# A causal mask written into the score banks by ScalarE and VectorE instead of added by TensorE

## The chip, the cores and the metric

The kernel runs on one core of a Trainium2 chip. The time is that of the device for one launch, in microseconds (us). TensorE multiplies matrices into PSUM, VectorE and ScalarE read and write PSUM and SBUF, GpSimd works on SBUF, SyncE issues the DMAs. Each engine works through its own list of instructions in order; semaphores tie the lists together.

## The reference

64 images of 3 x 224 x 224 are cut into 196 patches of 16 x 16 and embedded into 256 features; 32 text rows follow, so an image has S = 228 rows. Then come one attention block and one feed-forward block, each behind a layer norm and with a residual:

```python
h = patches @ W_embed + b_embed + pos_embed          # 196 rows, then 32 rows of txt
x = layernorm(h)
q, k, v = x @ Wq.T, x @ Wk.T, x @ Wv.T               # 16 heads of 16
scores = where(row < column, -inf, q @ k.T / 4)      # causal
h = h + softmax(scores) @ v @ Wo.T + bo
x = layernorm(h)
h = h + ternary(gelu(ternary(x, w_up)), w_down)      # 1024 hidden; rms-normalised input, weights -1, 0, 1
```

## The kernel before, in words

**Tiling.** Two images are one pair; there are 32 pairs. The rows of an image are two blocks of R = 114. A pair passes through four stages in four consecutive steps (`steps`, `step(t, hs)` in every engine's list): in step t pair t is embedded, normalised and turned into queries and keys (stage A); pair t-1 gets its values, its row scores and the maxima of its rows (B); pair t-2 its column scores, exponentials and weighted values (C); pair t-3 the output projection, the up product, gelu and down product (D). Steps 3 to 31 hold all four stages. Most products are done in parts: a high part and a low remainder of an operand are multiplied separately.

**Rounds.** A step has six rounds k = 0 to 5. Each round has, on TensorE, `scores_rows` (row scores: queries as the stationary operand, keys moving), then dense work, then `weighted_values`, then `scores_columns` (column scores: keys stationary, queries moving), then more dense work up to the next round. Both kinds of scores use the same four PSUM banks (`score`, four blocks of R columns in each, "slots"), one bank for each head of a group of four. So they alternate: the row scores of a round are read by VectorE, which takes maxima over them (`maxima_unit`, L983 to L988); the column scores are read by ScalarE (`exponential`, L681), which writes `pr`; GpSimd zeroes the masked half of the diagonal blocks of `pr` (`causal`, L1228). The maxima are transposed (`maxima_rows`, L542) and put into the queries (L997) before the column scores of the same image, so that the exponentials stay in range. `scores_rows` waits until the exponential has emptied the banks, `scores_columns` until the maxima have (`score_emptied`, L205).

**The mask.** A row's maximum may only be over the columns up to its own. After the row scores, 16 more matmuls a round (`cmask` moving, `idm` stationary, in the loop over `j` and `i` of `scores_rows`) add -1e30 above the diagonal of three blocks, in rounds 1 and 4 of two blocks.

**Order of the dense work.** The three `dense` banks are taken in turn by the list `DENSE` (L43): an item uses bank (index mod 3), and `emptied` (L185) makes it wait until the item that used the bank last has been read. The order on TensorE is written out by hand in `step` (L545); what stands behind the column scores runs while ScalarE computes the exponential, what stands behind the row scores runs while VectorE takes the maxima. ScalarE, VectorE and GpSimd have lists of their own with the same rounds. Parts that the text below speaks of: `embed` (18 matmuls for each half of the features, in six pieces of three), `values`, `projection`, `up` and its `gelu`, VectorE's remainders `gelu_lo` (L955), `down` (four parts for each block), `to_columns` (transposes "xt" and "x2t"), `queries` (L706) and `odd_keys` (L712) of ScalarE, which empty the query and key products, `hidden_columns` (L756), `value_rows` (L723), `context_hi` (L739), `unscaled` (L750, weighted values to SBUF, from where SyncE's `repack` sends them on by DMA).

Of the kernel before, what the change touches and what calls it, by code (L numbers as in the profile page):

```python
# [32 lines left out]
ROWS = [[(0, 1, 0), (1, 0, 2), (0, 0, 3)], [(1, 1, 0), (2, 1, 2)], [(3, 1, 0), (3, 0, 2), (2, 0, 3)]]  # L33
COLUMNS = [[(0, 0, 2), (0, 1, 1), (1, 1, 0)], [(1, 0, 0), (2, 0, 2)], [(3, 0, 2), (3, 1, 1), (2, 1, 0)]]
# [4 lines left out]
RMS_EPS = 1e-8  # L39
NEG = -1e30  # L40


DENSE = [("o", 0), ("o", 1), ("v", 0), ("emb", 0), ("x2t", 0), ("x2t", 1), ("spare", 0), ("up", 0), ("up", 1),  # L43
         ("up", 2), ("up", 3), ("up", 4), ("up", 5), ("up", 6), ("up", 7), ("mt", 0), ("emb", 1), ("ht", 0),
         ("ht", 1), ("v", 1), ("dn", 0), ("ss", 0), ("dn", 1), ("xt", 0), ("xt", 1), ("qk", 0), ("qk", 1),
# [18 lines left out]
def build(nc, x, txt, w_embed, b_embed, pos, wqkvo, bo, w_upT, w_downT, out):  # L64
    with ExitStack() as ctx:
# [3 lines left out]
        def sem(name):  # L69
# [5 lines left out]
        cmask = sb("cmask", [128, R + 96], BF16)  # L75
        onesb = sb("onesb", [128, 2], BF16)
# [78 lines left out]
                                        "ct", "x2t", "gelu", "sq", "w", "xn", "xn2"]}  # L155
# [3 lines left out]
                                        "mv2", "den2", "sc2", "nb2", "x2t", "gl", "accl", "ss", "fin", "w", "we", "wa", "tsum", "tbound", "tbelow", "tern"]}  # L159
# [41 lines left out]
        def values_of(t, k):  # L201

            return (t - 2, k + 1) if k < 5 else (t - 1, 0)

# [113 lines left out]
        def _(eng):  # L318
# [142 lines left out]
            def scores_columns(pair, q, emptied_by):  # L461
# [9 lines left out]
                for r, kb, slot in COLUMNS[third]:  # L471
                    m, par = divmod(r, 2)
                    c0 = b * S + kb * R
                    for i in range(4):
                        last = mm(score[0:R, i, slot * R:(slot + 2 - kb) * R], km[quad(i), buf, m, par, c0:c0 + R],
                                  qm[quad(i), par, buf, m, c0:b * S + S], start=True, stop=True,
                                  skip_group_check=True)
                last.then_inc(pe["st"], 1)

            def scores_rows(t, u, k):  # L480
# [7 lines left out]
                eng.wait_ge(*score_emptied(t, k, False))  # L488
                for r, qb, slot in ROWS[third]:
                    m, par = divmod(r, 2)  # L490
                    c0 = b * S + qb * R
                    for i in range(4):
                        mm(score[0:R, i, slot * R:(slot + 1 + qb) * R], qm[quad(i), par, 1 - u, m, c0:c0 + R],
                           km[quad(i), 1 - u, m, par, b * S:c0 + R], start=True, stop=False,
                           skip_group_check=True)
                every = 2 if third == 1 else 1
                n = 4 - every
                for j in range(4):
                    for i in range(4):
                        o = score[0:R, i, 0:4 * R].rearrange("p (x w) -> p x w", w=R)[:, 1:4:every, 32 * j:R]  # L500
                        above = cmask[quad(i), 96:96 + R - 32 * j].rearrange("p (o w) -> p o w", o=1)
                        last = mm(o, idm[quad(i), 96 - 32 * j:96 - 32 * j + R], above.broadcast_to([32, n, R - 32 * j]),
                                  start=False, stop=True, skip_group_check=True)
# [41 lines left out]
            def step(t, hs):  # L545
                u = hs % 2
                A, Bm, Cc, Dd = live(t), live(t - 1), live(t - 2), live(t - 3)
                for k in range(ROUNDS):
# [4 lines left out]
                    if A and k == 1:  # L553
                        embed(t, 0, 2, 4)
# [6 lines left out]
                    if Bm and k == 3:  # L561
                        values(t - 1, 1)
# [3 lines left out]
                    if Dd and k == 4:  # L566
                        down(t - 3, 0, 3)
                        sum_squares(t - 3)
                        down(t - 3, 1, 0)
                        down(t - 3, 1, 1)  # L570
# [6 lines left out]
                    if A and k == 0:  # L577
                        embed(t, 0, 0, 2)
                    if A and k == 1:
                        embed(t, 0, 4, 6)  # L580
                    if Dd and k == 1:
                        eng.wait_ge(a["xn2"], count(4, t - 3, 4))
                        to_columns(t - 3, "x2t", 0, xn)
                        to_columns(t - 3, "x2t", 1, xn)
                    if Bm and k == 2:
# [3 lines left out]
                    if Dd and k == 3:  # L589
                        for part in range(3):  # L590
                            down(t - 3, 0, part)
                    if Dd and k == 4:
                        down(t - 3, 1, 2)
                        down(t - 3, 1, 3)
# [765 lines left out]
```

## Time and profile before

| | |
|---|---|
| median of 3 runs | 1846.22 us (1843.19 to 1848.84) |
| profiled execution | 1847.57 us, span 1845.8 us |
| busy in the span | TensorE 1774.3, VectorE 1383.2, ScalarE 1197.8, GpSimd 880.2 us |
| mean granted clock of TensorE | 0.984 |

The span is the time from the first to the last instruction of the profiled execution; the rest of its time lies around it. In all rows times are microseconds from the start of the span unless marked ns. PE is TensorE, PEld its weight loads, DVE VectorE, ACT ScalarE, POOL GpSimd. `out<-in` names the tiles; 114x1824 is partitions by elements. A busy engine isn't necessarily at its peak: matmuls overlap, and their ends are modelled.

### The profile page before, as it was taken

The page shows a single profiled execution, that of the slowest core. Times are in us where ns is not written, and L with a number is a line of the kernel's source. Part 1 is how long each engine was busy: PE and PEld are TensorE (multiplying, and loading weights), DVE is VectorE, ACT ScalarE, POOL GpSimd, SP SyncE. Part 2 cuts the span into 40 slices and gives each one's busy share as a digit, 9 for nine tenths or more (in the row PEclk, how much of TensorE's full clock was granted, in tenths as well). Part 3 has the DMA queues.
Part 4 walks back from the last instruction along what each step waited for, and adds up shares of the span by engine and source line. Part 5 has one row for each costly group of instructions (what it writes and reads, how often), then busy time and mean ns, then how long its engine had stood idle before and what let it go on. Part 6 is the DMA issues. An engine that isn't in the chain of part 4 may idle for free.

```text
span 1845.8 us, 55213 instructions
## 1 busy us (share of the span) xinstructions
PE 1774.3 (96%) x23170; PEld 1477.1 (80%) x23170; DVE 1383.2 (75%) x2498; ACT 1197.8 (65%) x1728; POOL 880.2 (48%) x711
## 2 busy tenths in 40 slices
PE   5789999999999999999999999999999999999876
PEld 4678888888888888888888888888888888888755
DVE  5677777787777778777778777778777777877755
ACT  3357666667676666766666767666677666676643
POOL 2235454455544455545455545445554445554424
PEclk8899999999999999999999999999999999999988
DMA  5111011111011111101111101111101111100010
GB/s 177 30 46 49 19 52 51 55 51 51 20 49 51 55 52 50 37 32 51 54 55 50 52 17 52 51 55 51 51 23 45 51 55 53 50 27 16 24 32 22
DMA packets 64943, 85.97 MB, mean 47 GB/s; under 512 B 14306, under 2 KB 55750, under 8 KB 64440
## 3 DMA queue, kind: packets, MB, share of 16 engines
q1 hardware_dynamic: 64696, 82.44, 14.4%
q8 instruction: 184, 3.01, 0.7%
q14 instruction: 63, 0.52, 0.1%
HBM read 45.03 MB, written 14.94 MB: 32 GB/s over the span
## 4 chain that ended last, share of the span: by engine, by line
PE 91%; DVE 3%; issue 2%; DMA 1%; ACT 1%; POOL 1%; SPq 1%; POOLq 0%; DVEq 0%; ACTq 0%
PE dense L320 53%; PE score L320 23%; PE pvps L320 9%; PE dense L368 2%; PE dense L357 2%; PE dense L542 2%; DMA h<-txt 1%; ACT pr L681 1%; POOL acc L1247 0%; SPq L286 0%; DVE mx L983 0%; DMA km<-w_embed 0%; DVE st L968 0%; DVE mx L988 0%; DMA cxraw<-cxraw 0%
## 5 line engine op out<-in xcount | busy, mean ns | idle before, releaser
L1228 POOL TENSOR_SCALAR_AFFINE_SELECT pr<-pr 114x1368 f32<-114x1368 f32 x190 | 248.9, 1310 | 343.2 <-ACT pr L681 342.8
L681 ACT ACTIVATE pr<-score 114x1824 f32<-114x1824 f32 x190 | 321.5, 1692 | 76.9 <-PE score L320 76.6
L1247 POOL TENSOR_TENSOR acc<-acc,sq 128x456 f32<-128x456 f32 x190 | 240.5, 1266 | 23.7 <-POOL acc L1247 1.3
L983 DVE TENSOR_REDUCE mx<-score 114x4 f32<-114x912 f32 x192 | 211.9, 1104 | 46.1 <-PE score L320 46.0
L955 DVE TENSOR_TENSOR gl<-g 128x456 f16<-128x456 f32 x256 | 226.2, 931 | 19.0 <-ACT g L690 15.4
L320 PE MATMUL dense<-wdn,g 128*114 128x256 bf16 x992 | 228.4, 278 | 1.5 <-ACT g L690 1.1
L320 PE MATMUL dense<-wdn,gl 128*114 128x256 bf16 x992 | 223.2, 273 | 0.0
L320 PE MATMUL score<-qm,km 32*114 32x228 f32 (+1 forms) x4096 | 202.4, 322 | 15.5 <-DVE mx L985 7.4
L750 ACT ACTIVATE cxraw<-pvps 128x456 f32<-128x456 f32 x128 | 70.4, 550 | 224.7 <-PE pvps L320 223.0
L320 PE MATMUL score<-km,qm 32*114 32x228 f32 (+1 forms) x4096 | 202.7, 323 | 7.7 <-ACT pr L681 7.6
L320 PEld LDWEIGHTS score<-qm,km 32*114 32x114 f32 x4096 | 156.7, 173 | 60.5 <-issue 51.2
L320 PEld LDWEIGHTS score<-km,qm 32*114 32x114 f32 x4096 | 156.0, 174 | 44.5 <-issue 24.6
L320 PE MATMUL pvps<-pr,vp 114*32 114x228 f32 x4048 | 176.4, 315 | 1.9 <-POOL pr L1228 1.4
L1259 POOL TENSOR_TENSOR pw<-ve,exps 114x8 f32<-114x8 f32 x32 | 53.1, 1661 | 239.6 <-DVE ve L1140 239.6
L320 PEld LDWEIGHTS pvps<-pr,vp 114*32 114x32 f32 x4048 | 111.4, 110 | 57.9 <-issue 15.1
L690 ACT ACTIVATE g<-dense 128x456 f32<-128x456 f32 x256 | 141.3, 552 | 23.6 <-PE dense L320 23.2
L320 PE MATMUL dense<-pT_hi,we_hi 128*128 128x392 f32 x384 | 141.9, 370 | 9.9 <-DVE we_lo L892 9.9
L320 PE MATMUL dense<-xT_hi,wup 128*128 128x456 f16 x512 | 141.6, 359 | 3.5 <-DVE xT_lo L935 3.5
L698 ACT ACTIVATE sq<-g 128x456 f32<-128x456 f32 x256 | 141.9, 582 | 3.2 <-POOL acc L1247 3.2
L320 PE MATMUL dense<-xT_lo,wup 128*128 128x456 f16 x512 | 141.2, 358 | 0.0
L988 DVE TENSOR_REDUCE mx<-score 114x8 f32<-114x912 f32 x128 | 140.6, 1099 | 0.0
L320 PEld LDWEIGHTS dense<-wdn,g 128*114 128x114 bf16 x992 | 131.0, 132 | 9.6 <-ACT g L690 1.5
(141 smaller groups left out, 4161.6 us busy)
## 6 DMA issues: line engine op xcount, KB each, us to landing
xin<-x SPq DMA_DIRECT2D x64, 588.0 KB, 5.0
cxraw<-cxraw SPq DMA_DIRECT2D x512, 28.5 KB, 1.8
out<-h SPq DMA_DIRECT2D x64, 228.0 KB
rs<-cxraw SPq DMA_DIRECT2D x256, 28.5 KB, 1.8
h<-txt SPq DMA_DIRECT2D x32, 64.0 KB, 3.6
km<-wqkvo SPq DMA_DIRECT2D x1, 1024.0 KB, 11.6
h<-w_upT SPq DMA_DIRECT2D x1, 1024.0 KB, 12.1
km<-w_embed SPq DMA_DIRECT2D x1, 768.0 KB, 5.2
```

Source lines behind the costliest of these rows:

```text
L320: return nc.tensor.matmul(*args, **kw)
L357: last = nc.tensor.transpose(ps[0:w, b * D + m * 128:b * D + m * 128 + 128], hT[:, m, c0:c0 + w], ident[:])
L681: act(probs(pair, q), score[0:R, :, 0:4 * R], ACT.Exp, scale=float(HD) ** -0.5).then_inc(a["exp"], 1)
L690: act(g[:, m], bank_of("up", m)[:, 0:T2], ACT.Gelu).then_inc(a["gelu"], 1)
L698: act(sq[:, m % 4], g[:, m], ACT.Square).then_inc(a["sq"], 1)
L750: act(raw[:, k % 2].rearrange("p y s -> p (y s)"), pvps[:, 0:T2], ACT.Copy).then_inc(a["raw"], 1)
L955: tt(gl[:, m], g[:, m], hi_view(g[:, m]), ALU.subtract).then_inc(v["gl"], 1)
L983: nc.vector.tensor_reduce(mx[:, m, 1, x:128:32], score[0:R, :, 0:2 * R], AX.X, ALU.max)
L988: nc.vector.tensor_reduce(mx[:, third // 2, 0].rearrange("p (i y d) -> p i y d", i=4, y=2)[:, :, :, 0], score[0:R, :, 2 * R:4 * R].rearran ...
L1228: nc.gpsimd.affine_select(out=blocks, in_=blocks, compare_op=ALU.is_ge, fill=0.0, base=0, pattern=[[0, 4], [0, n], [1, R]], channel_multip ...
L1247: tt(acc[:], sq[:, 0] if m == 1 else acc[:], sq[:, m % 4], ALU.add).then_inc(p["acc"], 1)
L1259: tt(pw2[:], ve2[:], exps[:, 1:3], ALU.pow).then_inc(p["pw2"], 1)
```

## The change

Row scores now accumulate on a mask that is in the banks already. Behind each exponential of round k, ScalarE copies a triangle of -1e30 (`above`, bf16) into the slots of the next round's row scores that need a mask (`seed`): 3 blocks of 114 columns in each of 4 banks behind rounds 0, 1, 3 and 4, 2 blocks behind rounds 2 and 5. Behind round 1 ScalarE does two banks and VectorE the other two. `scores_rows` waits for these copies instead of the exponential and no longer sends mask matmuls; where there was no exponential in the round before (step 1 up to round 4) the mask matmuls stay. Whether a row-score matmul adds to the seed or overwrites what is there is set by the start flags of the column scores before it; the blocks are dealt to the slots anew for that, and the maxima follow. The exponential gets a bias of -40. The dense work is spread anew: the first half of the embedding goes 9 + 9 matmuls to rounds 0 and 1 (before 6 + 6 + 6), the second value product and its copy move from round 3 to round 1, the fourth part of the first down product from round 4 to round 3, one part of the second one from ahead of round 4's column scores to behind them. ScalarE's first embedding copy goes ahead of the exponential of round 1. ScalarE starts with a wait for the new mask, which GpSimd prepares.

```diff
@@ -30,19 +30,30 @@
-ROWS = [[(0, 1, 0), (1, 0, 2), (0, 0, 3)], [(1, 1, 0), (2, 1, 2)], [(3, 1, 0), (3, 0, 2), (2, 0, 3)]]
-COLUMNS = [[(0, 0, 2), (0, 1, 1), (1, 1, 0)], [(1, 0, 0), (2, 0, 2)], [(3, 0, 2), (3, 1, 1), (2, 1, 0)]]
+ROWS = [[(0, 1, 0, 2), (1, 1, 1, 2)], [(2, 1, 0, 1), (1, 0, 2, 1), (0, 0, 3, 1)], [(3, 1, 0, 1), (3, 0, 2, 1), (2, 0, 3, 1)]]
+CAUSAL = [2, 1, 1]
+COLUMNS = [[(1, 1, 0, True), (0, 0, 2, True), (0, 1, 1, False)], [(1, 0, 0, True), (2, 0, 2, True)],
+           [(2, 1, 0, True), (3, 0, 2, True), (3, 1, 1, False)]]
+SEEDS = {"act": {0: (0, 4), 1: (0, 2), 2: (0, 4), 3: (0, 4), 4: (0, 4), 5: (0, 4)}, "vector": {1: (2, 4)}}
+SHIFT = -40.0
-DENSE = [("o", 0), ("o", 1), ("v", 0), ("emb", 0), ("x2t", 0), ("x2t", 1), ("spare", 0), ("up", 0), ("up", 1),
+DENSE = [("o", 0), ("o", 1), ("v", 0), ("emb", 0), ("x2t", 0), ("x2t", 1), ("v", 1), ("up", 0), ("up", 1),
-         ("ht", 1), ("v", 1), ("dn", 0), ("ss", 0), ("dn", 1), ("xt", 0), ("xt", 1), ("qk", 0), ("qk", 1),
+         ("ht", 1), ("spare", 0), ("dn", 0), ("ss", 0), ("dn", 1), ("xt", 0), ("xt", 1), ("qk", 0), ("qk", 1),
...
@@ -73,6 +84,8 @@
+        above = sb("above", [R, R], BF16)
+        shift = sb("shift", [R, 1], F32)
...
@@ -201,6 +214,20 @@
+        def seeded(t, k):
+            return live(columns_of(t, k)[0]) and live(t if k == ROUNDS - 1 else t - 1)
+        def seeds_done(who, t, k):
+            return sum(1 for s in range(t + 1) for j in sorted(SEEDS[who]) if seeded(s, j) and (s, j) <= (t, k))
+        def seed_of(t, k, banks):
+            first = CAUSAL[(k + 1) % 3]
+            out_ = score[0:R, banks[0]:banks[1], 0:4 * R].rearrange("p i (x w) -> p i x w", w=R)[:, :, first:4]
+            shape = [R, banks[1] - banks[0], 4 - first, R]
+            return out_, above[:].rearrange("p (i x w) -> p i x w", i=1, x=1).broadcast_to(shape)
...
@@ -468,12 +495,12 @@
                 eng.wait_ge(*emptied_by)
-                for r, kb, slot in COLUMNS[third]:
+                for r, kb, slot, anew in COLUMNS[third]:
                     m, par = divmod(r, 2)
                         last = mm(score[0:R, i, slot * R:(slot + 2 - kb) * R], km[quad(i), buf, m, par, c0:c0 + R],
-                                  qm[quad(i), par, buf, m, c0:b * S + S], start=True, stop=True,
+                                  qm[quad(i), par, buf, m, c0:b * S + S], start=anew, stop=True,
                                   skip_group_check=True)
...
@@ -485,22 +512,30 @@
-                eng.wait_ge(*score_emptied(t, k, False))
-                for r, qb, slot in ROWS[third]:
+                before = (t, k - 1) if k else (t - 1, ROUNDS - 1)
+                masked = seeded(*before)
+                if masked:
+                    for who, done in (("act", a["seed"]), ("vector", v["seed"])):
+                        if before[1] in SEEDS[who]:
+                            eng.wait_ge(done, seeds_done(who, *before))
+                else:
+                    eng.wait_ge(*score_emptied(t, k, False))
+                for n, (r, qb, slot, step) in enumerate(ROWS[third]):
                     m, par = divmod(r, 2)
                     for i in range(4):
-                        mm(score[0:R, i, slot * R:(slot + 1 + qb) * R], qm[quad(i), par, 1 - u, m, c0:c0 + R],
-                           km[quad(i), 1 - u, m, par, b * S:c0 + R], start=True, stop=False,
-                           skip_group_check=True)
-                every = 2 if third == 1 else 1
-                n = 4 - every
-                for j in range(4):
-                    for i in range(4):
-                        o = score[0:R, i, 0:4 * R].rearrange("p (x w) -> p x w", w=R)[:, 1:4:every, 32 * j:R]
-                        above = cmask[quad(i), 96:96 + R - 32 * j].rearrange("p (o w) -> p o w", o=1)
-                        last = mm(o, idm[quad(i), 96 - 32 * j:96 - 32 * j + R], above.broadcast_to([32, n, R - 32 * j]),
-                                  start=False, stop=True, skip_group_check=True)
+                        o = score[0:R, i, 0:4 * R].rearrange("p (x w) -> p x w", w=R)
+                        keys = km[quad(i), 1 - u, m, par, b * S:c0 + R].rearrange("p (x w) -> p x w", w=R)
+                        last = mm(o[:, slot:slot + qb * step + 1:step], qm[quad(i), par, 1 - u, m, c0:c0 + R], keys,
+                                  start=not masked and n == 0, stop=masked, skip_group_check=True)
+                if not masked:
+                    n = 4 - CAUSAL[third]
+                    for j in range(4):
+                        for i in range(4):
+                            o = score[0:R, i, 0:4 * R].rearrange("p (x w) -> p x w", w=R)[:, CAUSAL[third]:4, 32 * j:R]
+                            over = cmask[quad(i), 96:96 + R - 32 * j].rearrange("p (o w) -> p o w", o=1)
+                            last = mm(o, idm[quad(i), 96 - 32 * j:96 - 32 * j + R], over.broadcast_to([32, n, R - 32 * j]),
+                                      start=False, stop=True, skip_group_check=True)
                 last.then_inc(pe["s"], 1)
...
@@ -551,23 +586,19 @@
                     if A and k == 1:
-                        embed(t, 0, 2, 4)
+                        embed(t, 0, 3, 6)
                     if Dd and k == 2:
                         hidden_rows(t, 1)
-                    if Bm and k == 3:
-                        values(t - 1, 1)
                     if t == 1 and k == 2:
                     if Dd and k == 4:
-                        down(t - 3, 0, 3)
                         sum_squares(t - 3)
                         down(t - 3, 1, 0)
-                        down(t - 3, 1, 1)
                     if A and k == 5:
...
@@ -575,23 +606,23 @@
                     if A and k == 0:
-                        embed(t, 0, 0, 2)
-                    if A and k == 1:
-                        embed(t, 0, 4, 6)
+                        embed(t, 0, 0, 3)
                     if Dd and k == 1:
                         to_columns(t - 3, "x2t", 1, xn)
+                    if Bm and k == 1:
+                        values(t - 1, 1)
                     if Bm and k == 2:
                     if Dd and k == 3:
-                        for part in range(3):
+                        for part in range(4):
                             down(t - 3, 0, part)
                     if Dd and k == 4:
-                        down(t - 3, 1, 2)
-                        down(t - 3, 1, 3)
+                        for part in range(1, 4):
+                            down(t - 3, 1, part)
                     if A and k == 4:
...
@@ -678,8 +709,14 @@
-                act(probs(pair, q), score[0:R, :, 0:4 * R], ACT.Exp,
+                act(probs(pair, q), score[0:R, :, 0:4 * R], ACT.Exp, bias=shift[:, 0:1],
+            def seed(t, k):
+                if k in SEEDS["act"] and seeded(t, k):
+                    pair, q = columns_of(t, k)
+                    eng.wait_ge(a["exp"], count(ROUNDS, pair, q + 1))
+                    act(*seed_of(t, k, SEEDS["act"][k]), ACT.Copy).then_inc(a["seed"], 1)
...
@@ -755,6 +792,7 @@
+            eng.wait_ge(p["w"], 9)
...
@@ -783,14 +821,14 @@
                         square(t - 3, 7)
-                    if Bm and k == 3:
-                        value_rows(t - 1, 1 - u, 1)
                     if A and k == 4:
                         normalized(h[0:R, hs], xn, rstd1[:], nb1, a["xn"], v["nb"], t)
+                    if A and k == 1:
+                        hidden_columns(t, 0)
                     if Cc and k in (0, 1, 3, 4):
...
@@ -801,15 +839,16 @@
                     exponential(*columns_of(t, k))
+                    seed(t, k)
                     if Bm and k == 0:
                         value_rows(t - 1, 1 - u, 0)
-                    if A and k == 1:
-                        hidden_columns(t, 0)
                     if Dd and k == 1:
                         hi_part("x2t", 1, xT2[0], t - 3)
+                    if Bm and k == 1:
+                        value_rows(t - 1, 1 - u, 1)
                     if Dd and k == 2:
...
@@ -868,6 +907,7 @@
+            eng.memset(shift[:], SHIFT)
...
@@ -979,15 +1019,26 @@
...
+            def seed(t, k):
+                if k in SEEDS["vector"] and seeded(t, k):
+                    pair, q = columns_of(t, k)
+                    eng.wait_ge(a["exp"], count(ROUNDS, pair, q + 1))
+                    nc.vector.tensor_copy(*seed_of(t, k, SEEDS["vector"][k])).then_inc(v["seed"], 1)
...
@@ -1066,6 +1117,7 @@
                         maxima_unit(t - 1, k)
+                    seed(t, k)
                     if t == 0 and k == 2:
...
@@ -1217,6 +1269,12 @@
+            eng.wait_ge(p["w"], 7)
+            eng.memset(above[:], 0.0).then_inc(p["w"], 1)
+            eng.wait_ge(p["w"], 8)
+            nc.gpsimd.affine_select(out=above[:], in_=above[:], compare_op=ALU.is_ge, fill=NEG, base=0,
+                                    pattern=[[-1, R]], channel_multiplier=1).then_inc(p["w"], 1)
+            eng.wait_ge(p["w"], 9)
```

## Rows read from the trace of the kernel before

**Rows 1.** The page, part 1: busy time, share of the span and number of instructions.

```profile
PE 1774.3 (96%) x23170; PEld 1477.1 (80%) x23170; DVE 1383.2 (75%) x2498; ACT 1197.8 (65%) x1728; POOL 880.2 (48%) x711
```

**Rows 2.** One step as a window: length; busy PE, PEld, DVE, ACT, POOL; clock, DMA, GB/s.

```profile
801.72:856.48 54.76, 54.76 (x725) 45.68 (x724) 42.32 (x77) 37.30 (x55) 27.70 (x23) 1.00 0.15 46
```

**Rows 3.** The chain of waits over that step: start, length, engine, tile, line, matmuls.

```profile
801.79 1.32 PE score L320 x40
...
810.93 3.24 PE dense L320 x18
...
816.51 1.42 PE dense L320 x12
...
819.23 0.98 PE score L320 x24
820.22 2.76 PE dense L320 x24
822.98 1.21 PE score L320 x32
...
832.33 1.32 PE score L320 x40
...
840.38 1.32 PE score L320 x40
...
847.01 2.67 PE dense L320 x18
849.68 1.21 PE score L320 x32
...
854.49 1.28 PE dense L320 x6
855.77 0.78 PE dense L368 x8
856.55 0.37 PE score L320
```

**Rows 4.** ScalarE: groups over six steps (busy, mean ns), then instructions in time.

```profile
L750 ACT ACTIVATE cxraw<-pvps 128x456 f32<-128x456 f32 x24 | 13.2, 550 | 42.6 <-PE pvps L320 42.2
L723 ACT ACTIVATE vp<-dense 114x512 f32<-114x512 f32 x12 | 9.1, 755 | 12.7 <-PE dense L320 12.7
...
811.89 1.70 ACT L681 ACTIVATE pr<-score 114x1824 f32<-114x1824 f32 x1
...
814.42 0.49 ACT L756 ACTIVATE hT<-dense 128x392 f32<-128x392 f32 x1
...
837.79 1.68 ACT L681 ACTIVATE pr<-score 114x1824 f32<-114x1824 f32 x1
839.37 0.58 ACT L739 ACTIVATE ct_hi<-cxraw 128x456 fp32r<-128x456 f32 x1
839.84 1.17 ACT L706 ACTIVATE qm<-dense,pmask 128x456 f32<-128x456 f32 x2
...
847.14 1.70 ACT L681 ACTIVATE pr<-score 114x1824 f32<-114x1824 f32 x1 [0.49 <-PE score L320]
```

**Rows 5.** VectorE's instructions in that step, in time.

```profile
808.78 4.28 DVE L955 TENSOR_TENSOR gl<-g 128x456 f16<-128x456 f32 x3 [0.28 <-ACT g L690]
...
816.33 1.11 DVE L983 TENSOR_REDUCE mx<-score 114x4 f32<-114x912 f32 x1
...
826.35 1.37 DVE L931 TENSOR_TENSOR pT_lo<-xin,pT_hi 128x1176 fp32r<-128x1176 f32 x1
```

**Rows 6.** Two longer gaps of TensorE: instructions in time, and windows as in rows 2.

```profile
84.12 1.05 PE L320 MATMUL score<-qm,km 32*114 32x228 f32 x24 [0.93 <-DVE mx L988]
...
1742.88 1.69 ACT L681 ACTIVATE pr<-score 114x1824 f32<-114x1824 f32 x1
...
1744.62 1.88 PE L320 MATMUL score<-km,qm 32*114 32x228 f32 x24 [2.70 <-ACT pr L681]
...
84.00:86.00 2.00, 1.74 (x30) 1.56 (x30) 2.00 (x4) 0.70 (x1) 0.00 (x0) 1.00 0.00 0
...
1744.60:1747.00 2.40, 2.38 (x40) 2.28 (x40) 2.37 (x4) 1.86 (x4) 2.12 (x2) 0.52 0.03 7
```

More of the change, by code:

```diff
@@ L154, in build @@
         a = {n: sem("a_" + n) for n in ["pix", "emb", "xt", "q", "v0", "exp", "raw", "km",
-                                        "ct", "x2t", "gelu", "sq", "w", "xn", "xn2"]}
+                                        "ct", "x2t", "gelu", "sq", "w", "xn", "xn2", "seed"]}
         v = {n: sem("v_" + n) for n in ["h", "st1", "mv1", "nb", "acc", "ve1", "ve2", "rms", "cx", "xt", "km",
                                         "max", "mq", "rs", "ones", "ct", "h2", "st2",
-                                        "mv2", "den2", "sc2", "nb2", "x2t", "gl", "accl", "ss", "fin", "w", "we", "wa", "tsum", "tbound", "tbelow", "tern"]}
+                                        "mv2", "den2", "sc2", "nb2", "x2t", "gl", "accl", "ss", "fin", "seed", "w", "we", "wa", "tsum", "tbound", "tbelow", "tern"]}
         p = {n: sem("p_" + n) for n in ["mask", "bo", "rstd1", "pw2", "acc", "accl", "ss", "w"]}
@@ L981, in maxima_unit, with two @@
                         eng.wait_ge(pe["mt"], count(2, pair, 1))
-                    m, x = (0, 0) if third == 1 else (third // 2, 16 - 8 * third)
-                    nc.vector.tensor_reduce(mx[:, m, 1, x:128:32], score[0:R, :, 0:2 * R], AX.X, ALU.max)
-                if 1 in parts and third == 1:
-                    nc.vector.tensor_reduce(mx[:, 1, 1, 16:128:32], score[0:R, :, 2 * R:4 * R], AX.X,
-                                            ALU.max).then_inc(v["max"], 1)
+                    if third == 0:
+                        nc.vector.tensor_reduce(mx[:, 0, 1, 16:128:32], two(0), AX.XY, ALU.max)
+                    else:
+                        nc.vector.tensor_reduce(mx[:, 1, 1, 32 - 16 * third:128:32], score[0:R, :, 0:2 * R], AX.X, ALU.max)
+                if 1 in parts and third == 0:
+                    nc.vector.tensor_reduce(mx[:, 0, 1, 0:128:32], two(1), AX.XY, ALU.max).then_inc(v["max"], 1)
                 elif 1 in parts:
-                    nc.vector.tensor_reduce(mx[:, third // 2, 0].rearrange("p (i y d) -> p i y d", i=4, y=2)[:, :, :, 0],
+                    nc.vector.tensor_reduce(mx[:, third - 1, 0].rearrange("p (i y d) -> p i y d", i=4, y=2)[:, :, :, 0],
                                             score[0:R, :, 2 * R:4 * R].rearrange("p i (y w) -> p i y w", y=2), AX.X,
                                             ALU.max).then_inc(v["max"], 1)
+            def two(slot):
+                return score[0:R, :, 0:4 * R].rearrange("p i (x w) -> p i x w", w=R)[:, :, slot:slot + 3:2]
+            def seed(t, k):
[3 more added lines that the diff above has]
+                    nc.vector.tensor_copy(*seed_of(t, k, SEEDS["vector"][k])).then_inc(v["seed"], 1)
             def maxima_in_queries(pair, buf, b):
```

## The prediction

> **What bounds the kernel now.** First the page's busy table: TensorE is busy for 96% of the span, the next engine for 75% [rows 1]. Then one steady step by itself: in its 54.76 us TensorE is busy all the time, at a granted clock of 1.00 (2.4 GHz), VectorE 42.3, ScalarE 37.3, GpSimd 27.7 [rows 2]. The exponentials repeat at that distance from step 3 to step 31, so 29 steps make 1588 of the 1846 us. Last the chain of waits of this step: it is a list of TensorE pieces alone [rows 3]. So whatever TensorE no longer has to do shortens the step, up to the point where it waits for somebody. The reader should see in the chain where a round begins: a score piece of 40 or 32 matmuls is the row scores with their mask matmuls; one of 24 or 16 is the column scores. I call the start of the row scores of round k R(k), and the start of the piece behind its column scores E(k). From the chain: R2 = 801.79, E3 = 820.22, R4 = 822.98, R5 = 832.33, R0 = 840.38, R1 = 849.68, E1 = 854.49, next R2 = 856.55 [rows 3]. (The chain marks a piece some 0.07 us later than the instruction rows do; distances agree.)
>
> **What goes.** In steady steps every round finds its mask written already, so all 96 mask matmuls of a step go. Row scores with masks take 1.32 us (1.21 in the two rounds that mask two blocks); as many score matmuls without a mask, the column scores, take 0.98 [rows 3]. Saving: 4 x 0.35 + 2 x 0.23 = 1.86 us a step. The first half of the embedding is cut in two parts instead of three, which saves one switch: six embedding matmuls alone take 1.28 and eighteen 3.24, 0.18 each [rows 3], so a switch is about 0.16. Reordered blocks, strided outputs and changed start flags keep the number of columns: 0 (bounds -0.1 and +0.2 a step, a guess around the 0.01 by which the score pieces of one size differ). The bias of the exponential is one more operand: 0. Together TensorE has 2.0 us a step less to do, 58 us in 29 steps if nothing new were waited for.
>
> **What comes.** Six seeds, copies of a bf16 mask into the score banks: 1368 elements a partition in rounds 0, 3 and 4, 912 in rounds 2 and 5, 684 on ScalarE and 684 on VectorE in round 1. Nothing before writes PSUM from these engines. ScalarE takes 1.70 us for 1824 elements and 0.55 for 456 [rows 4]: 0.84 ns an element and 0.17 fixed. From these, the nearest rows, I take 1.31, 0.93 and 0.74 us. The lower end is half the slope, 0.74 for 1368; the upper is the value copy, 0.755 us for 512 elements [rows 4], 1.14 ns an element, 1.73 for 1368. VectorE takes 1.37 for 1176 [rows 5]: 0.81 for 684 (ends 0.45 and 1.3). ScalarE's 37.3 us grow by 6.5, VectorE's 42.3 by 0.8: neither becomes the bound by load. What counts is the place: the next row scores now wait for the seed, the seed for the exponential, that for the column scores. The exponential starts 0.2 after E (847.14 [rows 4] against 847.01 less the 0.07) and a released matmul 0.05 after its releaser's end (1744.57 to 1744.62) [rows 6]; for a seed behind its own exponential I take 0.04 (bounds 0 and 0.2, a little to either side of that 0.05). So the next R is no earlier than E + 1.97 + seed: E + 3.28 (1368), E + 2.90 (912), E + 2.78 (round 1, where VectorE's half is ready last).
>
> **Stretch by stretch** (before, then after):
>
> *R2 to E3*, 18.43. TensorE alone would need 18.43 less two masks (0.70) and the value product, which leaves round 3 (1.42, 1.55 with its switch): 16.2. But the column scores of round 3 wait for the maxima, and VectorE starts these at 816.33, 14.6 after R2 [rows 5], behind eight gelu remainders, a reciprocal and the context, 0.8 later than the row scores were ready. The up products start 0.35 to 0.4 earlier than before, and the gelus and this backlog move forward by that at most: 14.2, then two reductions (2.12), 0.05 and 0.98: 17.35. Two other new waits hide behind it: the seed of round 2, and the transposes of round 3, whose input copy sits behind two squares and now ends 1.3 after the seed instead of after the exponential (813.59 to 814.91 [rows 4]), 0.35 late. So with masks and value product gone the maxima are late next.
>
> *E3 to R4*, 2.76: four quarters of the down product for three, 3.68, against the 3.28 needed: 3.68.
>
> *R4 to R5*, 9.35: less mask 0.23, less the quarter that moved up 0.92: 8.2. The cover of the seed is three quarters and the transposes, 2.76 + 0.8 = 3.6, so nothing waits. VectorE's context remainder waits for ScalarE's context copy, now behind a 1.31 us seed, with the bias and the maxima queued behind it; those end some 0.2 us before TensorE asks for them.
>
> *R5 to R0*, 8.05: 7.70 of TensorE. The exponential starts late already, behind the odd keys, and ends at 839.48 [rows 4], 0.83 before R0; the seed needs 1.02, so R0 comes 0.2 late: 7.9.
>
> *R0 to R1*, 9.30: mask -0.34, three embedding matmuls +0.54: 9.50. The first output projection writes the bank of the third query/key product, which ScalarE empties behind seed and context copy: 0.47 for the copy and 1.17 for the queries (839.37 to 841.01 [rows 4]), 1.54 after R0, against row scores of 0.98: +0.56. Then values and embedding (2.67 [rows 3] + 0.54 = 3.21) against 3.28: +0.07. Sum 10.1.
>
> *R1 to R2*, 6.87: R1 to E1 was 4.81 [rows 3], less mask 0.23, plus three embedding matmuls 0.54: 5.1. Then the cover: 0.78 of transposes and 1.55 of value product, 2.33, against 2.78: +0.45, 7.9. Queued behind VectorE's waiting seed is the remainder of the x2 columns, which waits for ScalarE behind the same exponential: nothing further. The embedding copy put ahead of the context copy is done while TensorE is in its weighted values.
>
> Sum: 17.35 + 3.68 + 8.2 + 7.9 + 10.1 + 7.9 = 55.1 against 54.76. TensorE gives 2.0 and waits some 2.3: 29 x 0.3 = 9 us. Steps 2 and 32 have less dense work for cover; there the exponential is waited for as it is (2.70 us at 1744.62 [rows 6]), a seed adds its length to such waits, and I take 3 us for both net of masks. ScalarE's first instruction waits for two more GpSimd operations at the start, shorter than its wait for the pixels: 0. DMA issues stay, and the repack transfers follow their raw copies. The profiled execution took 1847.6 (span 1845.8): + 12 = 1859.6; the median of the runs is 1.4 lower: 1858.
>
> **Rivals.** *Cheap seeds* (33%). At half the slope, the waits of rounds 5 and 1 and of round 0's embedding go, and 0.36 of the projection's; the maxima of round 3 stay late. The step is 54.15: 29 x -0.6 + 2 gives 1831. It decides from a seed of 1368 below about 1.0 us. For it: the covers after the change (3.21, 3.68, 3.6) lie within 0.4 of the need, so small prices flip the sign. Against it: no row of ScalarE is cheaper than 0.84 ns an element. The Trainium skill (ScalarE: Activation LUTs, Step-by-step: what each stage is for) says that ScalarE reaches PSUM faster than SBUF; no row before has such a write, and by that rule the seeds would come out shorter, on this rival's side.
> *A shorter backlog* (17%). Three of VectorE's eight gelu remainders take 1.43 us each [rows 5]; should the shift in time take 0.4 off one, R2 to E3 loses it and the step is even: 1846.
> *Backlog not moved* (11%). Seed and value copy now stand ahead of the first gelu; if the head start of the up products is lost to them, the maxima keep their 14.6: +0.4 a step, 1872. The upper end of the seed's price adds to the four exposed waits, 1.3 a step: 1897.
> *Clock* (4%). Behind a gap of 2.70 us the granted clock was 0.52 over 2.4 us; behind one of 0.93 it was 1.00 [rows 6]. The new gaps are 0.6 at most. If they lower it all the same, 2.4 us a step run at half speed: 1925. The skill's rule (TensorE: Matmul & The Clock Gate, What's actually happening) is that an idle TensorE falls to the lower of its two levels; with five gaps a step it speaks against the change.
> The forecast, 1850 to 1868, has the other 35%.
>
> **Range.** Nearer than 0.3% (5.5 us) counts as no change. Faster is the first rival, 33%; no change the second, 17%; slower the rest, 50%. The range 1822 to 1880 takes in cheap seeds to somewhat beyond their value, and the backlog that does not move; it leaves out full hiding (1790), the seed's dearest price and the clock.
>
> **What the changed profile would show.** ScalarE seeds of 1.31, 0.93 and 0.74 us; no mask matmuls after step 1; row-score pieces of 0.98; waits of TensorE for the seeds in rounds 5, 0 and 1, for the queries' copy ahead of the projection, and for the maxima in round 3; a step of 55.1. A step under 54.5, with the maxima of round 3 on time or seeds of half the length, would make it wrong.

## The result and the profile after

The changed kernel takes 1922.42 us (median of 4 runs, 1917.52 to 1923.29) against 1846.73: 1.041 times the time before, 95% interval 1.038 to 1.043. Slower was forecast, but by 12 us and not by 76; 1880 was the end of the range. The profiled execution took 1917.5, its span is 1915.8.

The page after, in the parts that answer to [rows 1]: busy time, granted clock in tenths over 40 slices, the chain of waits by engine.

```profile
PE 1733.0 (90%) x20178; PEld 1401.9 (73%) x20178; DVE 1448.5 (76%) x2530; ACT 1410.4 (74%) x1915; POOL 874.5 (46%) x713
...
PEclk8889999999999999999999999999999999999988
...
PE 41%; DVE 22%; ACT 21%; issue 14%; DMA 1%; SPq 1%; POOL 0%; ACTq 0%; DVEq 0%; POOLq 0%
```

The last of these lines as it was before the change:

```profile
PE 91%; DVE 3%; issue 2%; DMA 1%; ACT 1%; POOL 1%; SPq 1%; POOLq 0%; DVEq 0%; ACTq 0%
```

TensorE is busy 41 us less and yet the end comes 70 us later. The chain was 91% TensorE; now 43% of it stand on VectorE and ScalarE. The clock of the profiled execution is as high as before, 0.983 against 0.984; the other three runs of the changed kernel have 0.978 to 0.979 and take 4 to 6 us longer than the profiled one. One step as a window (columns as in [rows 2]):

```profile
835.80:892.71 56.91, 53.36 (x628) 43.19 (x629) 44.56 (x78) 44.13 (x61) 27.48 (x23) 1.00 0.15 45
```

And the waits of TensorE in five steps, 835.8 to 1120.3: whom it waited for, us in total, times, longest.

```profile
PE score L347 <- ACT score L719: 5.1, 15, 0.5
PE score L347 <- DVE score L1041: 3.1, 5, 0.6
PE score L347 <- DVE mx L1029: 2.6, 5, 0.5
PE dense L347 <- ACT qm L743: 2.6, 5, 0.5
PE score L347 <- DVE mx L1027: 2.3, 5, 0.5
PE dense L384 <- ACT hT L793: 2.0, 5, 0.4
```

A step is 56.91 us, 2.16 more than the 54.75 before. There are eight gaps of 0.2 to 0.6 us in it: before three row scores a ScalarE seed, before one the VectorE seed, and once each the maxima of rounds 3 and 4, the queries' copy and the embedding copy. Seven of them the forecast names, though it took those of the seed of round 2 and of the embedding copy for free. The eighth, the wait for the maxima of round 4 (L1029), it did not expect. From the first gelu table load of step 3 to that of step 32, 29 steps, the profile goes from 1587.8 to 1651.4 us, 63.6 more; 8.2 of the rest are lost before step 3's load, and 1.8 won after step 32's.

The step by the stretches of the forecast, from the starts of the score matmuls in the instruction rows:

| | before | forecast | after |
|---|---|---|---|
| R2 to E3 | 18.43 | 17.35 | 17.84 |
| E3 to R4 | 2.76 | 3.68 | 3.63 |
| R4 to R5 | 9.35 | 8.2 | 8.85 |
| R5 to R0 | 8.04 | 7.9 | 8.14 |
| R0 to R1 | 9.31 | 10.1 | 10.32 |
| R1 to R2 | 6.86 | 7.9 | 8.13 |
| step | 54.75 | 55.1 | 56.91 |

The instructions of ScalarE, VectorE, GpSimd and TensorE in time answer to [rows 4] and [rows 5]. First the context product and the maxima of round 3, then the stretch up to the column scores of round 4, last the seed of round 0 and the row scores that it releases:

```profile
849.49 1.08 DVE L984 TENSOR_TENSOR cxraw<-cxraw,rs 128x456 f32<-128x456 f32 x1
850.49 1.10 DVE L1023 TENSOR_REDUCE mx<-score 114x4 f32<-114x912 f32 x1
...
853.84 1.78 ACT L712 ACTIVATE pr<-score,shift 114x1824 f32<-114x1824 f32 x1 [1.02 <-PE score L347]
...
855.65 1.31 ACT L719 ACTIVATE score<-above 114x1368 f32<-114x1368 bf16 x1
...
856.90 0.57 ACT L776 ACTIVATE ct_hi<-cxraw 128x456 fp32r<-128x456 f32 x1
857.03 1.42 POOL L1286 TENSOR_SCALAR_AFFINE_SELECT pr<-pr 114x1368 f32<-114x1368 f32 x1
...
857.50 1.43 DVE L989 TENSOR_TENSOR ct_lo<-cxraw,ct_hi 128x456 fp32r<-128x456 f32 x1 [1.53 <-ACT ct_hi L776]
...
859.34 1.10 DVE L1025 TENSOR_REDUCE mx<-score 114x4 f32<-114x912 f32 x1
...
861.59 0.66 PE L347 MATMUL score<-qm,km 32*114 32x114 f32 x12 [0.52 <-DVE mx L1029]
...
883.12 1.32 ACT L719 ACTIVATE score<-above 114x1368 f32<-114x1368 bf16 x1
...
884.58 1.05 PE L347 MATMUL score<-km,qm 32*114 32x228 f32 x24 [0.21 <-ACT score L719]
```

The same remainder and select in the kernel before:

```profile
822.54 0.63 DVE L949 TENSOR_TENSOR ct_lo<-cxraw,ct_hi 128x456 fp32r<-128x456 f32 x1 [0.73 <-ACT ct_hi L739]
822.87 1.57 POOL L1228 TENSOR_SCALAR_AFFINE_SELECT pr<-pr 114x1368 f32<-114x1368 f32 x1
```

The seed's price is what was taken: 1.31 us, 0.03 behind its exponential. Two prices are not. The exponential takes 1.78 us with the bias operand instead of 1.70 [rows 4]. And VectorE's context remainder takes 1.43 us; it took 0.63 before. There it started 0.33 us ahead of GpSimd's select; now it starts inside the select, ends half a microsecond behind it, and the maxima of round 4 come 0.52 late for TensorE. A third thing differs: TensorE starts 0.14 us after the end of the seed of round 0 (883.12 + 1.32 to 884.58), where 0.05 was taken. It is 0.15 behind the seeds of rounds 5 and 1 and 0.05 behind the seed of round 2.

### The profile page after: what moved, and what is told of

It is laid out like the page before. It is cut to its first block, busy times and chain, and to the rows that moved or that the text cites. A ratio compares the mean times of both kernels' runs of the same rounds, so it can differ in the third digit from the quotient of the medians.

```text
span 1915.8 us, 49452 instructions
## 1 busy us (share of the span) xinstructions
PE 1733.0 (90%) x20178; PEld 1401.9 (73%) x20178; DVE 1448.5 (76%) x2530; ACT 1410.4 (74%) x1915; POOL 874.5 (46%) x713
## 4 chain that ended last, share of the span: by engine, by line
PE 41%; DVE 22%; ACT 21%; issue 14%; DMA 1%; SPq 1%; POOL 0%; ACTq 0%; DVEq 0%; POOLq 0%
PE dense L347 23%; PE score L347 13%; ACT pr L712 12%; DVE gl L995 6%; PE pvps L347 4%; DVE rs L981 3%; ACT score L719 2%; DVE qm L1048 2%; DVE mx L1029 2%; ACT qm L743 2%; DVE mx L1027 2%; DVE mx L1025 2%; ACT sq L735 2%; ACT ct_hi L776 2%; ACT g L727 1%
## 5 line engine op out<-in xcount | busy, mean ns | idle before, releaser
L712 ACT ACTIVATE pr<-score,shift 114x1824 f32<-114x1824 f32 x190 | 338.6, 1782 | 99.2 <-PE score L347 98.9
L1286 POOL TENSOR_SCALAR_AFFINE_SELECT pr<-pr 114x1368 f32<-114x1368 f32 x190 | 244.3, 1286 | 362.7 <-ACT pr L712 362.7
L347 PE MATMUL score<-qm,km 32*114 32x114 f32 (+1 forms) x4096 | 204.2, 325 | 44.8 <-DVE mx L1029 27.4
L347 PEld LDWEIGHTS score<-km,qm 32*114 32x114 f32 x4096 | 158.0, 173 | 107.2 <-issue 63.6
L719 ACT ACTIVATE score<-above 114x1368 f32<-114x1368 bf16 (+1 forms) x187 | 204.8, 1095 | 5.9
L1025 DVE TENSOR_REDUCE mx<-score 114x4 f32<-114x912 f32 x128 | 141.0, 1101 | 32.8 <-PE score L347 32.8
L1029 DVE TENSOR_REDUCE mx<-score 114x8 f32<-114x912 f32 x128 | 140.6, 1098 | 0.0
```

The lines of the kernel that those rows point to most:

```text
L347: return nc.tensor.matmul(*args, **kw)
L712: act(probs(pair, q), score[0:R, :, 0:4 * R], ACT.Exp, bias=shift[:, 0:1], scale=float(HD) ** -0.5).then_inc(a["exp"], 1)
L719: act(*seed_of(t, k, SEEDS["act"][k]), ACT.Copy).then_inc(a["seed"], 1)
L1025: nc.vector.tensor_reduce(mx[:, 1, 1, 32 - 16 * third:128:32], score[0:R, :, 0:2 * R], AX.X, ALU.max)
L1029: nc.vector.tensor_reduce(mx[:, third - 1, 0].rearrange("p (i y d) -> p i y d", i=4, y=2)[:, :, :, 0], score[0:R, :, 2 * R:4 * R].rearrang ...
L1286: nc.gpsimd.affine_select(out=blocks, in_=blocks, compare_op=ALU.is_ge, fill=0.0, base=0, pattern=[[0, 4], [0, n], [1, R]], channel_multip ...
```

## The experiments

Steps and stretches are read as above; e5, e6 and e9 to e11 are one run each, and their steps are read to 0.05. All start from the changed kernel unless said otherwise.

**e1: no bias on the exponential.**

```diff
-                act(probs(pair, q), score[0:R, :, 0:4 * R], ACT.Exp, bias=shift[:, 0:1],
+                act(probs(pair, q), score[0:R, :, 0:4 * R], ACT.Exp,
```

> The changed kernel with the exponential as before (no bias operand). Theory 1, the added operand lengthens the exponential from 1.69 to 1.78 us, and in four or five rounds of a step the exponential stands in the chain that sets the next row scores: exponential back at 1.69, step 56.9 less 0.36 to 0.45, so 56.5, total about 1909. Rival: the 0.09 us is taken up by waits on VectorE, step stays at 56.9.

1908.29 us, step 56.56. The operand costs 0.35 a step: 0.08 to 0.10 in each stretch but E3 to R4 and R4 to R5. Theory 1 holds.

**e2: no seeds and no mask matmuls, in the new spread** (nor the bias; VectorE's seed goes likewise).

```diff
-                    for who, done in (("act", a["seed"]), ("vector", v["seed"])):
-                        if before[1] in SEEDS[who]:
-                            eng.wait_ge(done, seeds_done(who, *before))
+                    eng.wait_ge(*score_emptied(t, k, False))
...
-                if k in SEEDS["act"] and seeded(t, k):
+                if False:
```

> The changed kernel without any mask in steady steps: neither seeds nor mask matmuls, row scores wait for the exponential again, no bias; the causal mask of the maxima is left out of the computation. The dense work is spread as in the changed kernel. Theory 1, the loss is the seeds in the chain and what they delay on ScalarE and VectorE: step 54.1 (TensorE 52.7 and VectorE's backlog before round 3's maxima), total about 1830. Rival, the new spread of the dense work costs by itself: step stays above 55.5, total above 1870.

1824.18 us (ratio 0.988, 0.985 to 0.991), step 53.95, of which R2 to E3 17.39: the forecast without seeds, and within 0.04 the 17.35 that it gave to VectorE's backlog. So TensorE's saving and that backlog were sized rightly. Against e1 the six seeds cost 2.6 us a step; the forecast had 1.2 for them. TensorE is busy 52.90 us in this step and waits 1.05, all of it for the maxima of round 3. The changed kernel, with the same matmuls, has 53.36 booked as busy, so that of the 58 us of work that the forecast takes away the busy table shows 41.

**e3: the new spread with the old mask matmuls.**

```diff
-            return live(columns_of(t, k)[0]) and live(t if k == ROUNDS - 1 else t - 1)
+            return k in () and live(columns_of(t, k)[0]) and live(t if k == ROUNDS - 1 else t - 1)
```

> The changed kernel with the mask matmuls of the kernel before in every round, no seeds, no bias: the new spread of the dense work alone. Theory 1: the step of the free mask plus 1.86 us of mask matmuls, less some 0.5 that hides behind VectorE's backlog: 55.0 to 55.9, total 1855 to 1880. Rival, the spread is neutral: 54.8, total 1847.

(without bias) 1872.53 us, ratio 1.014 (1.011 to 1.017), step 55.51. The spread alone costs 0.76 a step: with the value product gone from round 3 TensorE stands before its column scores until the maxima are there. The chain of this kernel over R2 to E3 (start, us, what) is off TensorE for all of the backlog:

```profile
878.27 2.22 DVE gl L995 x2
880.49 0.46 issue
880.95 1.60 DVE gl L995
882.54 1.20 DVE qm L1048 x2
883.75 1.50 DVE rs L981
...
886.83 1.11 DVE mx L1027
887.95 0.04 issue
887.99 1.05 PE score L347 x24
```

**e4: the seeds with the old spread.**

```diff
-                        embed(t, 0, 3, 6)
+                        embed(t, 0, 2, 4)
...
+                    if Bm and k == 3:
+                        values(t - 1, 1)
...
-                        for part in range(4):
+                        for part in range(3):
```

(and the other moves undone)

> The seeds with the dense work spread as before: the mask alone. Theory 1, each seed is paid where the dense work behind the column scores is shorter than 3.4 us (rounds 0, 1, 3 and 4), so R0 to R1 10.2, R1 to R2 7.5, R2 to E3 18.6, E3 to R4 3.4, R4 to R5 9.8, R5 to R0 8.1: step 57.6, total about 1940. Rival, the new spread brought nothing: 56.9 or less.

1966.07 us (two runs, 10 us apart), ratio 1.065 (1.058 to 1.072), step 58.40 against 57.6 expected: R2 to E3 took 19.06 where 18.6 was expected, E3 to R4 3.38, R4 to R5 9.84, R5 to R0 8.23, R0 to R1 10.31, R1 to R2 7.58. The rival falls: with seeds the new spread is worth 1.5 us a step, without them it costs 0.3 (e7) to 0.8 (e3). In R2 to E3 TensorE waits 0.25 us for the x2 remainder, 0.53 for the seed of round 2 and 0.41 for the embedding copy, none of which it does in the kernel before; which of them the 18.6 had left out is open.

**e5: GpSimd's select shortened in one round of six** (on e1).

```diff
+                if gi == 5:
+                    blocks = blocks[:, 0:1, 0:1]
                 nc.gpsimd.affine_select(out=blocks, in_=blocks, compare_op=ALU.is_ge, fill=0.0, base=0,
-                                        pattern=[[0, 4], [0, n], [1, R]], channel_multiplier=-1).then_inc(p["mask"], 1)
+                                        pattern=[[0, 1 if gi == 5 else 4], [0, 1 if gi == 5 else n], [1, R]],
+                                        channel_multiplier=-1).then_inc(p["mask"], 1)
```

> e1_no_bias with GpSimd's zeroing of the masked exponentials cut to one block of one bank in one of six rounds (the one whose exponential is taken in round 3), so the causal mask is left out of part of the probabilities. Theory 1, VectorE's context remainder (1.43 us in the changed kernel, 0.63 before) waits for the GpSimd select beside it, and the maxima behind it are then late for the column scores of round 4: remainder back at 0.63, R4 to R5 from 8.86 to about 8.35, step 56.0, total about 1893. Rival, it is late only because ScalarE's copy is late: nothing changes, step 56.55, total 1908.

**e6: the context copy ahead of the seed in round 3** (on e1).

```diff
                     exponential(*columns_of(t, k))
+                    if Cc and k == 3:
+                        context_hi(t - 2, 0)
                     seed(t, k)
...
-                    if Cc and k == 3:
-                        context_hi(t - 2, 0)
```

> e1_no_bias with ScalarE's context copy of round 3 ahead of the seed instead of behind it. Theory 1, the seed's 1.31 us ahead of this copy is what makes the maxima of round 4 late: copy and remainder 1.3 us earlier, R4 0.1 later (seed behind a 0.47 us copy), R4 to R5 from 8.86 to 8.2 to 8.3, step 56.0 to 56.1, total about 1894. Rival, the remainder runs into the GpSimd select wherever it is put: step stays at 56.5.

e5 took 1893.95 us, step 55.93; e6 1887.09, step 55.95. Both bring R4 to R5 from 8.84 to 8.26, the same as with no seed at all (e2, 8.25), so the late maxima of round 4 are gone in both. VectorE in e5 with GpSimd's rows, and in e6:

```profile
903.53 0.28 POOL L1288 TENSOR_SCALAR_AFFINE_SELECT pr<-pr 114x114 f32<-114x114 f32 x1
```

```profile
903.90 0.63 DVE L989 TENSOR_TENSOR ct_lo<-cxraw,ct_hi 128x456 fp32r<-128x456 f32 x1 [1.44 <-ACT ct_hi L776]
```

```profile
899.94 0.63 DVE L989 TENSOR_TENSOR ct_lo<-cxraw,ct_hi 128x456 fp32r<-128x456 f32 x1
```

In e5 the remainder comes as late as in the changed kernel but finds no long select, and takes 0.63; in e6 it comes before the select. It needs both, the copy late behind the seed and the select in its way; both rivals fall, each as the sole cause. Their totals lie 7 us apart with the same step. In the traces 6.4 of the 6.8 us between the spans stand outside the 29 steps, 2.6 before and 3.8 after, and the granted clock is lower there in e5 (0.86 against 1.00 from 125 to 150 us, 0.83 against 0.88 from 1800 us on); why it is lower was not tested.

**e7: the kernel before without its mask matmuls.**

```diff
-                every = 2 if third == 1 else 1
-                n = 4 - every
-                for j in range(4):
-                    for i in range(4):
...
-                        last = mm(o, idm[quad(i), 96 - 32 * j:96 - 32 * j + R], above.broadcast_to([32, n, R - 32 * j]),
-                                  start=False, stop=True, skip_group_check=True)
```

> The kernel before without the 96 mask matmuls a step; nothing else changed, so the maxima go over whole blocks (the mask of the maxima is left out; the probabilities are still masked). It measures what the masks cost TensorE in the old order. Theory 1, 1.86 us a step: step 52.9, total about 1793. Rival, VectorE's backlog before the maxima of round 3 and the exponential of round 1 take part of it: step 53.5 or more, total above 1808.

1811.56 us, ratio 0.980 (0.978 to 0.981), step 53.61: the rival's number holds, but not the places that it names. Of the 1.86 us of mask matmuls only 1.14 come back. R1 to R2 does not move at all (6.86 to 6.88), R2 to E3 gives 0.35 of 0.7. The masks were cheaper than their matmuls. What TensorE waits for in 284 us, and the two waits of one step:

```profile
PE dense L320 <- DVE xT_lo L927: 1.9, 6, 0.3
PE score L320 <- DVE mx L977: 1.3, 6, 0.2
```

```profile
834.50 1.10 DVE L975 TENSOR_REDUCE mx<-score 114x4 f32<-114x912 f32 x1
...
835.52 1.10 DVE L977 TENSOR_REDUCE mx<-score 114x4 f32<-114x912 f32 x1
...
836.76 1.05 PE L320 MATMUL score<-qm,km 32*114 32x228 f32 x24 [0.20 <-DVE mx L977]
...
841.18 0.56 PE L320 MATMUL dense<-xT_hi,wup 128*128 128x456 f16 x2 [0.32 <-DVE xT_lo L927]
```

In round 1 it is the maxima: they start 1.56 us after R1, as in the kernel before (1.57), behind VectorE's small operations of the layer norm, and the column scores wait for them. In R2 to E3 it is the x2 remainder, at the head of the up products; the maxima of round 3 end at 856.55, 0.36 before their column scores start.

**e8: seeds behind rounds 3 and 4 only.**

```diff
-            return live(columns_of(t, k)[0]) and live(t if k == ROUNDS - 1 else t - 1)
+            return k in (3, 4) and live(columns_of(t, k)[0]) and live(t if k == ROUNDS - 1 else t - 1)
```

(and the value product back in round 3, the embedding in three parts, the context copy as in e6, no bias; the two down parts stay where the change put them)

> Seeds only behind rounds 3 and 4, where the dense work behind the column scores can be made 3.6 us long; mask matmuls in the other rounds; dense work as before but for the fourth quarter of the first down product (to round 3) and one of the second (behind the column scores of round 4); context copy ahead of the seed in round 3; no bias. Theory 1, a seed is free where the cover is at least 3.3 to 3.7 us: two masks of 0.35 less, step 54.1, total about 1828. Rival, ScalarE's and VectorE's queues behind the seeds eat it: step 54.8 or more.

1834.04 us against 1848.01, ratio 0.992 (0.990 to 0.994). The total is 6 us above the expected 1828: in the profiled execution (1838.3) the 29 steps take 18.7 us less than before, but 8.2 are lost ahead of them. The step is 54.12, as expected to 0.02, and in it TensorE never stands:

```profile
856.52:910.64 54.12, 54.12 (x693) 44.87 (x692) 42.34 (x77) 39.77 (x57) 27.58 (x23) 1.00 0.15 47
```

This beats both kernels with the mask of the maxima kept. e7 is faster still, and its softmax is the same in exact arithmetic, since any bound serves as the number subtracted; but the bound is then looser, and how far scores may spread before exponentials vanish was not tried.

**e9: round 1's seed on ScalarE alone** (on e6).

```diff
-SEEDS = {"act": {0: (0, 4), 1: (0, 2), 2: (0, 4), 3: (0, 4), 4: (0, 4), 5: (0, 4)}, "vector": {1: (2, 4)}}
+SEEDS = {"act": {0: (0, 4), 1: (0, 4), 2: (0, 4), 3: (0, 4), 4: (0, 4), 5: (0, 4)}, "vector": {}}
```

> e6_context_first with the whole seed of round 1 on ScalarE (1368 elements, 1.31 us) instead of half on each engine. Theory, the seed's length is paid in full in this round: the halves end 0.90 after the exponential and release TensorE 0.15 later, the whole ends 1.34 after it and releases TensorE 0.05 later, so R1 to R2 from 8.02 to about 8.36, step 56.3, total about 1897. Rival, VectorE's wait for the exponential in this round delays its own work behind it, and freeing it gives that back: step 55.95 or less.

1906.12 us, R1 to R2 8.46, step 56.44. The seed is paid in full, 0.44 us for one that ends 0.44 later. VectorE was expected to release TensorE 0.1 later than ScalarE does; it did so after 0.15 us in e6, and ScalarE after 0.14 here. Splitting it was worth 0.5 a step, and waiting for the exponential cost VectorE nothing.

**e10: no seed in round 2** (on e6; two-block mask matmuls in round 3 instead).

```diff
-            return live(columns_of(t, k)[0]) and live(t if k == ROUNDS - 1 else t - 1)
+            return k in (0, 1, 3, 4, 5) and live(columns_of(t, k)[0]) and live(t if k == ROUNDS - 1 else t - 1)
```

> e6_context_first with round 2's seed taken out and the two-block mask matmuls in round 3 instead. Theory 1, this seed lengthens R2 to E3 although TensorE waits there for the maxima anyway, because ScalarE's squares behind it and with them GpSimd's sums move against VectorE's context product (1.00 us instead of 0.63): product back at 0.63, R2 to E3 from 17.75 to 17.4, step 55.6, total about 1877. Rival, the backlog sets this stretch whatever stands in round 2: 17.75, step 55.95, total 1887.

1879.39 us, step 55.58, R2 to E3 17.38 against 17.75. VectorE's context product in e6, beside GpSimd's sums, and in e10:

```profile
892.84 3.96 POOL L1305 TENSOR_TENSOR acc<-acc,sq 128x456 f32<-128x456 f32 x3 [0.38 <-ACT sq L735]
...
893.48 0.99 DVE L984 TENSOR_TENSOR cxraw<-cxraw,rs 128x456 f32<-128x456 f32 x1
```

```profile
887.23 2.72 POOL L1305 TENSOR_TENSOR acc<-acc,sq 128x456 f32<-128x456 f32 x2
...
888.28 0.63 DVE L984 TENSOR_TENSOR cxraw<-cxraw,rs 128x456 f32<-128x456 f32 x1
```

With the seed the sums start 0.64 us ahead of the product, without it 1.05: the first meets it early in a sum, the second near its end. The 0.36 us of the product are the 0.37 of the stretch. So theory 1 holds.

**e11: the bias alone, on the kernel before.**

```diff
-                act(probs(pair, q), score[0:R, :, 0:4 * R], ACT.Exp,
+                act(probs(pair, q), score[0:R, :, 0:4 * R], ACT.Exp, bias=shift[:, 0:1],
```

> The kernel before with the bias operand on the exponential and nothing else (the operand multiplies both numerator and denominator of the softmax by the same factor). Theory, its 0.09 us shows only where an exponential stands in TensorE's way: in the kernel before that is round 1 alone, step 54.75 to 54.85, total 1847 to 1851. Rival, it is paid in several rounds as in the changed kernel: step 55.1, total 1858.

1851.11 us beside 1849.35, step 54.84, the whole of the 0.09 in R1 to R2 (6.94) and R2 to E3 (18.46). The same operand costs 0.09 a step here and 0.35 in the changed kernel.

## Why the prediction was wrong

Three steps of it failed: the bias taken at nothing, the maxima of round 4 taken for punctual, and the seed of round 2 taken for hidden. A fourth, the time from a seed's end to the matmul that it releases, was sized too small.

- **What goes** was right. e2, which has neither mask nor seed, has a step of 53.95 with 52.90 us of TensorE work, against 52.8 by the forecast (54.76 less 2.0).
- **The seeds' lengths** and their place in the chain were right: 1.31, 0.94 and 0.75 us on ScalarE, 0.87 for 0.81 on VectorE. The first rival, cheap seeds, falls with that. ScalarE wrote PSUM at 0.82 ns an element and read it at 0.84 [rows 4]. The Trainium skill (ScalarE: Activation LUTs, Step-by-step: what each stage is for) says that ScalarE reaches PSUM faster than SBUF; these rows show no gain in length.
- **"The bias of the exponential is one more operand: 0"** failed. It is 0.09 us on each exponential, and 0.35 of the 1.8 us by which a step was missed, since the change has just put four of the six exponentials into TensorE's way (e1, e11).
- **R4 to R5, "those end some 0.2 us before TensorE asks for them"**, is the largest miss, 0.6. The forecast moved the context remainder in time and kept its 0.63 us. At the later time it meets the GpSimd select and takes 1.43 (e5, e6). VectorE's busy time of a step grew by 2.2 us, where the forecast had only the seed's 0.8.
- **R2 to E3, "two other new waits hide behind it: the seed of round 2"** holds for TensorE's waits, but the seed does not hide: it moves GpSimd's sums against VectorE's context product, which is in the backlog, 0.4 (e10). In the changed kernel the maxima of round 3 start 14.69 us after R2, about the 14.6 of the rival of a backlog that does not move. Its reason falls all the same: in e10 the seed of round 1 and the value copy still stand ahead of the first gelu, and the maxima start 14.23 after R2, with 14.2 forecast. The rival of a shorter backlog falls too; three gelu remainders still take 4.29 us, 1.43 each.
- **R5 to R0, R0 to R1, R1 to R2** were each some 0.2 too short. 0.09 of each is the bias. Another 0.1 of each is the release: TensorE starts 0.14 to 0.15 us after the end of the seeds of rounds 5, 0 and 1, and the forecast took 0.05, from a single row [rows 6]. Why it is longer there than behind the seed of round 2 (0.05) is open. In R1 to R2 VectorE's half is 0.06 longer than taken.
- **Steps outside the steady ones**: 3 us forecast; the span's 70.0 less 29 x 2.16 leaves 7.4. The loss is at the start: the table load of step 3 comes 8.2 us later than before, in e2, without seeds, 2.0 later.
- **Slips in the sums** of the rivals, of 2 to 3 us each, decide nothing: by the terms that it lists the step with cheap seeds is 54.05 and not 54.15, 0.4 us in 29 steps give 1870 and not 1872, and 2.4 give 1928 and not 1925.
- **The clock** stayed: 0.983 against 0.984, with eight gaps a step of at most 0.6 us. In the steady step it was 1.00. So the fourth rival falls, though its 1925 lies nearest to the measured time. The Trainium skill's rule (TensorE: Matmul & The Clock Gate, What's actually happening) is that an idle TensorE falls to the lower of its two levels; this did not show in the steady step with its gaps of at most 0.6 us.

In sum the misses are 0.35 + 0.6 + 0.4 + 0.4 a step, 29 times 1.8 = 52 us, and 4 at the ends, of the 58 by which the profiled execution (1917.5) lies above the 1859.6 forecast for it. The direction came out because TensorE's cover was nearly used up in the forecast too. It is luck in part: the forecast stood on 0.3 us a step, less than three of the misses by themselves, and all of them happened to point the same way. The size did not come out, since each further 0.1 us on ScalarE or VectorE then costs 29 times itself, and the range, made from cheap seeds and a backlog that does not move, held neither a price of the bias nor prices that change with the neighbour.

## What to carry to other kernels

Moving work from the busiest engine onto a chain that this engine waits for pays only in those rounds where the cover is longer than the whole new chain: two seeds of six gave 14 us (e8), all six cost 76, and still 39 without the bias and with the context copy ahead (e6). When instructions move in time, ask of each SBUF operation on VectorE which GpSimd instruction it will now start beside, and don't keep its duration from the old trace. An operand or a copy of 0.1 us that costs nothing under cover costs its full length in every round once the cover is gone.

## What was not expected of the hardware

- A bias operand from SBUF lengthens a 114x1824 exponential from 1.69 to 1.78 us.
- A VectorE product of 128x456 in SBUF took 0.63 us by itself, 1.43 when it started 0.47 us into a GpSimd select of 1.42, 0.99 and 1.08 when 0.64 and 0.56 into a GpSimd sum.
- A ScalarE copy from bf16 into PSUM takes 0.94 us for 912 and 1.31 for 1368 elements a partition; VectorE's takes 0.87 for 684.
